# Attention and expert layers on one core: moving shift rows to ScalarE and context lo parts to GpSimd

## What was changed

The negated shift rows are written by ScalarE (an activation with scale -1) where VectorE wrote them (a multiplication by -1). The context's lo parts are made by GpSimd in two operations, the bias added in place into `o_part` and then hi subtracted, where VectorE made them in one; in GpSimd's list they stand after the division of the other half, or ahead of it. The two lo parts of the last batch's second half stay on VectorE.

```diff
+        ctx_biased = sem("ctx_biased")
...
 # ScalarE
+                elif kind == "SH":
+                    f, S = i % 2, STEPS * B + i
+                    if S > 1:
+                        act.wait_ge(shift_loaded, 64 * (S - 1))
+                    nc.scalar.activation(shift_row[f][:, :], job_bank[0:4 * HC, 0:CH], ACT.Copy,
+                                         scale=-1.0).then_inc(job_read["SH"], 1)
...
+            job("SH", 0, 0)
             for i in range(4):
                 job("V", 0, i, first_bank[(i + 1) % 2])
...
-                        if kind in ("XT", "QK", "V", "OP") and part != 0:
+                        if part != 0:
                             job(kind, b + off, i)
...
 # VectorE
-                dve.wait_ge(job_ready[kind], nth(kind, B, i))
-                if kind == "SH":
-                    f = i % 2
-                    S = STEPS * B + i
-                    if not (isinstance(S, int) and S < 2):
-                        dve.wait_ge(shift_loaded, 64 * (S - 1))
-                    v.tensor_scalar(shift_row[f][:, :], job_bank[0:4 * HC, 0:CH], -1.0, None,
-                                    ALU.mult).then_inc(job_read["SH"], 1)
...
-                    job("SH", 0, 0)
...
-                    if u in SPLITS and not (first and SPLITS[u][0]):
-                        off, f, k = SPLITS[u]
-                        split_lo(b + off, f, k)
...
 # GpSimd
+            def split_lo(B, f, k):
+                wait_apart(pool, ctx_hi, split_no(B, f, k) + 1, passed["pool"])
+                g.tensor_scalar(o_part[f][:, :], o_part[f][:, :], bias[:, 2, k:k + 1], None, ALU.add).then_inc(ctx_biased, 1)
+                wait_apart(pool, ctx_biased, split_no(B, f, k) + 1, passed["pool"])
+                g.tensor_tensor(cT[f][1][:, k, :], o_part[f][:, :], cT[f][0][:, k, :].bitcast(F32),
+                                ALU.subtract).then_inc(ctx_split, 1)
...
                 copy_v(b, 3, first)
                 if not first:
+                    split_lo(b - 1, 0, 1)
                     divide(b - 1, 1, 1)
                     add_bias(b - 1, 0)
+                    split_lo(b - 1, 1, 1)
...
                 divide(b, 1, 0)
+                split_lo(b, 0, 0)
                 if not first:
                     residual(b - 1, 1)
                 if last:
                     for e in range(6, EARLY):
                         weight_lo(e)
+                split_lo(b, 1, 0)
```

More of the change, by code:

```diff
@@ L1059, in job @@
                                                ALU.subtract).then_inc(job_read[kind], 1)
-                    return
-                if kind in ("V", "OP"):
-                    return
-                dve.wait_ge(job_ready[kind], nth(kind, B, i))
-                if kind == "SH":
-                    f = i % 2
-                    S = STEPS * B + i
-                    if not (isinstance(S, int) and S < 2):
-                        dve.wait_ge(shift_loaded, 64 * (S - 1))
-                    v.tensor_scalar(shift_row[f][:, :], job_bank[0:4 * HC, 0:CH], -1.0, None,
-                                    ALU.mult).then_inc(job_read["SH"], 1)
             def sum_recip(B, f, k):
```

## The program it belongs to

```
x = x + layernorm(attention(layernorm(x)))     # x: 8 x 1024 x 256, 16 heads of 16
x = x + layernorm(experts(layernorm(x)))       # 16 experts and a shared one, top 8

scores = einsum('bhqd,bhkd->bhqk', q, k)       # q is divided by sqrt(16)
attn = softmax(scores)
ctx = einsum('bhqk,bhkd->bhqd', attn, v)
out = ctx @ out_w.T + out_b
```

## Baseline

| what | value |
|---|---|
| median of 3 runs | 2856.01 us (2855.09 to 2858.19) |
| profiled execution | 2851.14 us, span 2849.4 us |
| TensorE matmul busy | 2746.2 us, 96% |
| VectorE busy | 2233.9 us, 78% |
| ScalarE busy | 1632.6 us, 57% |
| GpSimd busy | 954.7 us, 34% |

### Profiler output for the unedited kernel

The page is one execution under the profiler, slowest core; times in us unless marked ns, Lnnn a source line. Parts: engine busy times, 40 slices in busy tenths (PEclk is TensorE's granted clock), DMA queues, the critical chain, the costliest instruction groups (busy, mean ns, idle before and its releaser), DMA issues.

```text
span 2849.4 us, 47584 instructions
## 1 busy us (share of the span) xinstructions
PE 2746.2 (96%) x16514; PEld 1685.8 (59%) x16514; DVE 2233.9 (78%) x4679; ACT 1632.6 (57%) x3095; POOL 954.7 (34%) x997
## 2 busy tenths in 40 slices
PE   5999999999999999999999999999999999999997
PEld 3434333343343343333433388888888888888886
DVE  4898998999999999999999667666666666666654
ACT  1477777777777777777778843333333333333332
POOL 4041462543533624625435545111111111111112
PEclk8899999999999999999999999999999999999999
DMA  5313422343234134333432323222222222232221
GB/s 88 55 27 57 65 60 54 57 85 57 56 63 64 42 65 64 64 56 59 69 64 72 88 78 105 82 79 77 73 82 83 79 79 71 83 82 79 79 74 54
DMA packets 136639, 197.32 MB, mean 69 GB/s; under 512 B 22336, under 2 KB 84816, under 8 KB 134352
## 3 DMA queue, kind: packets, MB, share of 16 engines
q1 hardware_dynamic: 136400, 194.29, 30.6%
HBM read 108.74 MB, written 17.30 MB: 44 GB/s over the span
## 4 chain that ended last, share of the span: by engine, by line
PE 82%; SPq 6%; DVE 5%; ACT 4%; issue 2%; POOL 1%; DMA 1%; POOLq 0%; ACTq 0%; DVEq 0%
PE o_bank L557 14%; PE y_bank L680 13%; PE g_bank L666 13%; PE u_bank L666 13%; PE sm_bank L547 12%; PE st_bank L535 7%; PE job_bank L581 4%; SPq L339 3%; DVE score_max L1036 3%; ACT probs L925 3%; PE job_bank L590 2%; PE job_bank L602 1%; SPq L352 1%; SPq L363 1%; SPq L364 1%
## 5 line engine op out<-in xcount | busy, mean ns | idle before, releaser
L1036 DVE TENSOR_REDUCE score_max<-sm_bank 128x1 f32<-128x512 f32 x2048 | 1302.3, 681 | 114.4 <-PE sm_bank L547 110.7
L925 ACT ACTIVATE probs<-st_bank 128x512 f32<-128x512 f32 x2023 | 1077.8, 601 | 319.0 <-PE st_bank L535 316.5
L547 PE MATMUL sm_bank<-qk_stack 64*128 64x512 f32 x2048 | 804.3, 465 | 18.7 <-DMA qk_stack<-qk_stack 10.5
L535 PE MATMUL st_bank<-qk_stack 64*128 64x512 f32 x2023 | 753.3, 453 | 30.1 <-ACT probs L925 24.5
L547 PEld LDWEIGHTS sm_bank<-qk_stack 64*128 64x128 f32 x2048 | 332.5, 187 | 581.6 <-DVE score_max L1036 537.9
L557 PE MATMUL o_bank<-probs,v_quad 128*32 128x512 f32 x4096 | 545.5, 605 | 9.1 <-ACT o_sb L833 7.0
L1193 DVE TENSOR_TENSOR h<-gate_act,u_bank 128x512 f32<-128x512 f32 x256 | 176.2, 688 | 312.9 <-ACT gate_act L887 312.9
L887 ACT ACTIVATE gate_act<-g_bank 128x512 f32<-128x512 f32 x272 | 162.4, 597 | 418.1 <-PE u_bank L666 418.0
L535 PEld LDWEIGHTS st_bank<-qk_stack 64*128 64x128 f32 x2023 | 313.7, 184 | 99.6 <-ACT probs L925 74.6
L898 ACT ACTIVATE h_hi<-h 128x512 fp32r<-128x512 f32 x272 | 172.2, 633 | 325.5 <-DVE h L1196 287.8
L680 PE MATMUL y_bank<-f_w_hi,h_hi 128*128 128x256 f32 x1088 | 311.7, 286 | 0.1
(11 more groups left out here) (200 smaller groups left out, 3874.5 us busy)
## 6 DMA issues: line engine op xcount, KB each, us to landing
cb<-comb_dram SPq DMA_DIRECT2D x256, 256.0 KB, 3.6
qk_stack<-qk_parts SPq DMA_DIRECT2D x360, 128.0 KB
x_in<-in_x SPq DMA_DIRECT2D x8, 1024.0 KB, 6.6
o_part<-o_sb SPq DMA_DIRECT2D x256, 32.0 KB, 2.0
sum_part<-o_sb SPq DMA_DIRECT2D x256, 32.0 KB, 2.0
x_res<-in_x SPq DMA_DIRECT2D x16, 512.0 KB, 3.9
x<-x_res SPq DMA_DIRECT2D x16, 512.0 KB, 3.1
f_x_in<-x SPq DMA_DIRECT2D x16, 512.0 KB, 3.9
```

The source lines that it names most:

```text
L535: mm(bank_of(tile)[:, :], k_stack[q][p][rows, kc * CH:(kc + 1) * CH], q_stack[q][p][rows, f * HALF:(f + 1) * HALF], start=True, stop=True) ...
L547: mm(sm_bank[n % RING][:, :], q_stack[q][p][rows, tok:tok + CH], k_stack[q][p][rows, half * HALF:(half + 1) * HALF], start=True, stop=True ...
L925: nc.scalar.activation(probs[kc % 2][:, j, :], bank_of(4 * U + j)[:, :], ACT.Exp).then_inc(exp_done, 1)
L1036: v.reduce_max(score_max[f][:, HC * (2 * p + e) + c, half:half + 1], sm_bank[n % RING][:, :], AX_X).then_inc(smax_read, 1)
```

## Measured

Run time stayed within half a per cent, down by 0.19%.

| kernel | median | runs | ratio to before, 95% interval |
|---|---|---|---|
| before | 2856.29 us (2852.95 to 2862.35) | 16 | |
| changed | 2851.27 us (2847.39 to 2855.70) | 16 | 0.9981 [0.9974, 0.9989] |

The change makes the kernel 5.0 us faster, 0.19% (2851 us was forecast). The single execution that was profiled does not show this: 2851.26 us, against 2851.14 us for the one of before.

What follows compares the result with a forecast made beforehand. TensorE was taken to set the pace, with VectorE spilling over in tight units. Gains of 3.5, 1.6 and 1.6 us made 6.7, less 2 us for ScalarE, about 5 us net: 2851 us, range 2843 to 2858.

Steps and rivals of the forecast that it cites:

- What bounds the kernel: Attention phase, 710 to 920 us: TensorE sets the pace, busy 204.20 of 210 us; VectorE, at 196.52, can spill over.
- The lo parts: 30 splits taken off VectorE: 0.25 us each for two per batch in seven batches, 0.1 us for sixteen others.
- the reciprocal's seed: Around 694 us, split and seed share a 3.06 us unit, 0.35 us over bare; the split was given 0.25 us.
- The negations: Negation at the start of a batch meets statistics on VectorE: about 0.1 us, twice in eight batches, 1.6 us.
- ScalarE's cost: 63 more small ScalarE operations, each ahead of an exponential TensorE needs: 0.03 us each, 2 us back.
- the strongest case for a slower kernel: Late ScalarE holds score tiles back 0.2 us per negation, 13 us against 7 won: 2862 us; chance of slower 0.10.
- GpSimd's cost: GpSimd's pair costs about 2.5 us in place of 0.8, but finishes before the output projection two units later.
- forecast net of 5 us: Whole kernel: 6.7 us off, less 2 us back for ScalarE, about 5 us off.
- a gain of 6.7: VectorE's relief over the kernel: 3.5 and 1.6 us from splits, 1.6 us from negations, 6.7 us off.

## Afterwards

### Why the prediction was right in its time and wrong in its sum

A unit is here the time from the start of one context product to the start of the next; the units of a batch are numbered 0 to 63.

**The main cause of the outcome.** The change takes VectorE work out of four units of each batch in which VectorE had more to do than the unit lasts, and shortens those (4, 10, 12 and 18) by 0.35, 0.19, 0.35 and 0.19 us, about 8 us over the kernel. Only 5.0 us arrive (2856.29 to 2851.27 us), because TensorE gets earlier to a point where it waits for a DMA, in unit 14: the shift row of step 2, which SyncE's queue issues behind 28 stack loads and eight gather transfers. With that shift row sent ahead of the gather, unit 14 lasts 2.73 or 2.74 us in every batch, and the same change is worth 11.4 us (2850.43 to 2838.99 us): in the two traces 8 us are the shorter units, and 3.3 us come from a stretch at 1.2 GHz late in the last batch, which of these two only the kernel without the change had.

- **What bounds the kernel: right.** The prediction said that TensorE sets the pace and VectorE spills over where it has more than its four reductions. The trace of the change shows this unit by unit: outside the four units, unit 14 and unit 40 (0.03 us) no unit's median moved by over 0.02 us, although some 40 us of VectorE operations went.
- **The lo parts: right in total, mis-sized in both halves.** The prediction gave 0.25 us to each of 14 (3.5 us) and 0.1 us to each of 16 in longer units (1.6 us), 5.1 us. The 14 measured 0.35 us each, 4.9 us, all of the excess of their unit; of the others, only one unit in each full batch moved, by 0.03 us. The prediction put down part of the 0.35 us to the reciprocal's seed in the same unit. But the trace of before held the answer: unit 12 has a lo part and no seed, and lasts 722.32 - 719.26 = 3.06 us as well. In the changed kernel unit 4 keeps the seed (0.42 us) and lasts 2.70 us.
- **The negations: right in kind, wrong in place and too small.** The prediction looked for 1.6 us at the start of the batch. That unit did not move. The gain was in units 10 and 18, where the negation meets VectorE's statistics in a short unit, 0.19 us each. Moved alone, the shift rows brought 4.4 us (2855.97 to 2851.60): 2.8 us from these units and, in the profiled execution, 0.9 us from a shorter unit 14. Why that one was shorter is not shown.
- **ScalarE's cost: wrong, and with it the strongest case for a slower kernel.** The prediction set 2 us against the gain for 63 operations in front of exponentials. With the shift rows alone moved, no unit got longer by over 0.02 us, and the units that the change does not touch added up to the same 173.1 us a batch. In the stretch from 710 to 920 us ScalarE is busy for 165.21 of 210 us, and it fits 249 ns once in eight units.
- **GpSimd's cost: right, if a little low.** The pair takes 1.57 + 1.28 = 2.85 us (2.5 forecast). In batch 3 it is done at 694.1 us, and the output projection first reads it at 697.58 us.
- **The step that failed: nothing was set down for the transfers.** The prediction asked which engine runs ahead and not which transfer will then be late. With the lo parts alone moved, their 4.9 us did not arrive (ratio 1.0006 [0.9997, 1.0016]): unit 14 grew from 3.6 to 7.1 us above the 2.73 us that it takes unhindered (summed over the batches), and unit 15 grew by 1.7 us. That the forecast net of 5 us came out is luck: a gain of 6.7 that should have been 8, less a ScalarE cost of 2 that was none, comes to nearly the same as the gain of 8 less 3 given back.

The issue times of the queue before would have shown the danger. In batches 1 to 7 the last of the four transfers of the shift row was issued 41.9 to 43.2 us into the batch, and unit 14 began at 41.5 to 41.7 us: the row was late already (waits of 7.0 us in all). In the changed kernel unit 14 begins at 40.6 to 40.8 us and the last transfer is issued at 41.1 to 43.2 us. So the queue moves forward too in most batches, and there most of the gain got through: full batches fell from between 194.4 and 195.3 us to between 193.3 and 193.9. In batches 4 and 7 it did not. Unit 14 took 5.0 us there, and a stretch of 3.4 us at 1.2 GHz came with each. Why the transfer was later in these two than in the others was not tested.

**The clock.** In the changed kernel's trace TensorE's granted clock is at its lower level, 1.2 GHz, from 922.0 us for 3.4 us, right after a wait of 2.83 us for the shift row; the trace of before has no such stretch between its start-up and the last 13 us. Such stretches do not seem to be the change's own, though: in 28 executions the kernel before had mean clocks from 0.985 to 0.989, and took 2857.2 to 2860.4 us at 0.985 and 2848.6 to 2850.5 us at 0.989. The changed kernel with the shift row early had 0.989 in five of five. The Trainium skill, page "TensorE: Matmul & The Clock Gate", section "HAM oscillation — how this bites in real kernels", tells of a kernel whose waits for DMA put the clock back each time, and advises doing more tiles' work ahead of each wait, so that the clock stays up. The runs here agree in kind: with the wait at unit 14 gone, none of the four traces has a stretch at 1.2 GHz behind that unit. But a wait is not always followed by one. With the lo parts alone moved, TensorE's weight loads waited 2.74 us for the shift row in batch 3 and the clock held, and 2.75 us in batch 7 and it fell. In unit 47 of the last batch, where TensorE waits for VectorE to free `job_bank`, the kernel before waited 1.69 us and its clock held; with the shift row early it waited 1.69 us and the clock fell for 10.2 us; the changed kernel with the shift row early waited 2.0 us and its clock held. What decides this was not tested.

TensorE's busy share does not tell these kernels apart: it was 96% at 2849.4, 2849.5 and 2838.2 us. The Trainium skill, page "Trainium Kernel Development and Optimization", section "Performance Expectations", calls matmul busy time a bad metric for how close a kernel is to roofline, because matmuls are pipelined. The traces agree that it tells little here: it does not move with 11 us. Whether pipelining is the reason no run here shows. What told the third kernel from the other two was the share of the DMA queue in the chain that ended last, 6% before, 7% with the change, 0% with the shift row early.

### What to carry to other kernels

Cost an operation taken off a helper engine by the unit in which it ran: in this kernel, where the unit was longer than its like without that operation, the whole excess was the gain, and elsewhere it was next to nothing. With the shift row early, moving 14 of 30 lo parts and 16 of 64 negations made a full batch as short (193.3 us) as moving all. Then follow the winner to its next wait for a transfer: put the issue times of the queue beside the units, and if a transfer is already late there, reorder the queue too; here two swapped calls turned 5 us into 17 (5.5 us of it by themselves).

### What the hardware showed that was not expected

- Some waits of 1.7 to 2.8 us were followed by a stretch of TensorE at 1.2 GHz, and so cost more than the wait. A stretch of 10.2 us at 1.2 GHz in the last batch cost 3.3 us (units 48 to 62 took 39.9 us with it and 36.6 us without), and much of the 13 us by which executions of the kernel before differ goes with their mean clock (2848.6 to 2850.5 us at 0.989, 2857.2 to 2860.4 us at 0.985). Not all of it does: at 0.986 alone they range from 2853.8 to 2861.6 us.
- One profiled execution was blind to a difference of 0.19%, as it came out with equal spans, 2849.4 and 2849.5 us. Its units were not: over batches 1 to 6 of the kernel before, 63 of the 64 stay within a range of 0.03 us, and 37 within 0.01 us, so that their medians showed a gain of 0.03 us.
- GpSimd needed 1570 ns to add a bias per partition to 128x512 elements in place and 1282 ns to subtract two such tensors: the form with one tensor operand was the slower. They also differ in where and in what type they write, and which of these makes the difference was not tested.
